# Row gathers issued after the squares, and exponentials divided by their sums before the transposes, in a fused attention and mixture-of-experts kernel

## The edit

On POOL the token numbers of unit i+2 are copied at the start of turn i, the squares are taken out of the norm, and the gather of unit i+2 is issued after the squares and ahead of the rest of the norm. On DVE the bias of the next queries and keys goes between the merge of the score blocks and the maxima. The exponentials are multiplied by the inverses of their sums ahead of the transposes, one half at a time, the second half ahead of the first masked weights. The transposes of the inverse sums, their copy on ACT and the multiplication after the values product are gone; the values product writes in another order, and its two halves are put together with the 0/1 column `owner`.

```diff
+            def squares(t):
                 pool.wait_ge(s["qk_biased"], t + 1)
                 nc.gpsimd.tensor_tensor(sq, qkb[:, :], qkb[:, :], ALU.mult).then_inc(s["sq_ready"], 1)
+
+            def rms_norm(t, base):
                 wait("ss_ready", t + 1)
...
-            def gather(t, base):
-
-                step(nc.gpsimd.tensor_copy(toks[:, :], tok_of[:, bass.ds(t * US, US)]), base)
-                pool.sem_inc(s["pool_held"], 1)
+            def next_toks(t):
+                if not (isinstance(t, int) and t == 0):
+                    wait("xg_loaded", t * (16 * US))
+                nc.gpsimd.tensor_copy(toks[:, :], tok_of[:, bass.ds(t * US, US)]).then_inc(s["toks_ready"], 1)
+
+            def gather(t):
+                wait("toks_ready", t + 1)
...
             def turn(i, base, ahead=2):                      # POOL
                 steps[0] = 0
+                if ahead >= 2:
+                    next_toks(i + 2)
+                keys_and_x(i)
+                if ahead >= 1:
+                    squares(i + 1)
                 next_places(i)
-                keys_and_x(i)
+                if ahead >= 2:
+                    wait("gT_ps", i + 2)
+                    gather(i + 2)
                 if ahead >= 1:
                     rms_norm(i + 1, base)
                 if ahead >= 2:
                     stage(i + 2)
                 expert_rows(i)
-                if ahead >= 2:
-                    wait("gT_ps", i + 2)
-                    gather(i + 2, base)
...
-            def keep_l(t):                                   # ACT
-                act.wait_ge(s["l_ps"], t + 1)
-                copy(lT[:, :], S[:, 0, :]).then_inc(s["l_kept"], 1)
...
-            def inverse_sums(t):                             # DVE
-                dve.wait_ge(s["exp_done"], t * 2 + 2)
-                step(V.reciprocal(rl[:, :], lsum[:, :]), cur[0])
-                for eo in range(2):
-                    q = slice(eo * WIN, (eo + 1) * WIN)
-                    V.tensor_copy(rlw[q, :, :, eo, :], rl[q, :].rearrange("p (j a) -> p a j", j=HP).unsqueeze(3).to_broadcast([WIN, 4, HP, DH])
-                                  ).then_inc(s["rlw_ready"], 1)
+            def divide(t, half):
+                dve.wait_ge(s["exp_done"], t * 2 + half + 1)
+                n = slice(half * NU // 2, (half + 1) * NU // 2)
+                step(V.reciprocal(rl[:, n], lsum[:, n]), cur[0])
+                ex = e_sb[:, half * NP // 2:(half + 1) * NP // 2, :, :].rearrange("p u a k -> p (u a) k")
+                V.tensor_tensor(ex, ex, rl[:, n].unsqueeze(2).to_broadcast([P, NU // 2, WIN]), ALU.mult).then_inc(s["e_scaled"], 1)
...
             def attention_rows(t):
                 dve.wait_ge(s["pv_ps"], t + 1)
-                dve.wait_ge(s["l_kept"], t + 1)
-                step(V.tensor_tensor(lT[:, :].rearrange("p (a c) -> p a c", a=2), S[:, 2:4, 0:D],
-                                     lT[:, :].rearrange("p (a c) -> p a c", a=2), ALU.mult), cur[0])
-                pv4 = lT[:, :].rearrange("p (a g e q) -> p g a e q", a=2, g=DC, e=2)
-                V.tensor_tensor(at[:, :].rearrange("p (g a q) -> p g a q", g=DC, a=2),
-                                pv4[:, :, :, 0, :], pv4[:, :, :, 1, :], ALU.add).then_inc(s["at_ready"], 1)
+                pv = S[:, 2:4, 0:D].rearrange("p a (e r) -> p a e r", e=2)
+                rows = at[:, :].rearrange("p (a r) -> p a r", a=2)
+                step(V.tensor_scalar(rows, pv[:, :, 0, :], owner[:, 0:1], None, ALU.mult), cur[0])
+                V.scalar_tensor_tensor(rows, pv[:, :, 1, :], owner[:, 1:2], rows, ALU.mult, ALU.add).then_inc(s["at_ready"], 1)
...
             def turn(e, i, last, ahead=2):                   # DVE
                 steps[0] = 0
+                merge_blocks(i)
+                if ahead >= 1:
+                    bias_qk(i + 1)
                 maxima(i)
-                if ahead >= 1:
-                    bias_qk(i + 1)
...
                     square_sums(i + 1)
+                divide(i, 0)
                 expert_evicted(i)
+                divide(i, 1)
                 weights_low(i)
-                inverse_sums(i)
                 weights_high(i)
...
             def transpose_exp(t, half):                      # PE
-                pe.wait_ge(s["exp_done"], t * 2 + half + 1)
+                pe.wait_ge(s["e_scaled"], t * 2 + half + 1)
...
-                    hidden(i + 1, 1, 0, HIDDEN // 2)
-                transpose_sums(i)
-                if ahead >= 1:
-                    hidden(i + 1, 1, HIDDEN // 2, HIDDEN)
+                    hidden(i + 1, 1)
                 values_product(i)
```

More of the change, by code:

```diff
@@ L110, in attention_and_experts @@
         warm = sb("warm", [P, 1])
-        rlw = sb("rlw", [P, 4, HP, 2, DH])
         aTh, aTl = sb("aTh", [P, DC, P], F32R), sb("aTl", [P, DC, P], F32R)
@@ L200, in attention_and_experts @@
             gap_ready gap_exp wtop_ready xs_ready xT_ps xT_ready qk_ps qk_biased sq_ready ss_ready qw_ready
-            qkn_ready v_ps v_ready qkT_ps khalo_ready q_kept k_kept s_ps max_ready
-            exp_done pT_ps pT_low pT_high rlw_ready l_ps l_kept pv_ps at_ready aTh_ready aT_ready o_ps acc_done xres_loaded
+            qkn_ready v_ps v_ready qkT_ps khalo_ready q_kept k_kept s_ps merged max_ready
+            exp_done pT_ps pT_low pT_high e_scaled pv_ps at_ready aTh_ready aT_ready o_ps acc_done xres_loaded
             xres_ready xg_loaded gT_ps gTh_ready gT_ready h_ps h_evicted h_split y_ps y_evicted y_stored
-            y_free gathered0 gathered1 gathered2 gathered3 combined stored0 stored1 stored2
+            toks_ready y_free gathered0 gathered1 gathered2 gathered3 combined stored0 stored1 stored2
             stored3""".split()
@@ L391, in stage @@
                 nc.gpsimd.tensor_copy(xs[:, :], xn_all[:, bass.ds(t, 1), :]).then_inc(s["xs_ready"], 1)
-            def rms_norm(t, base):
+            def squares(t):
                 pool.wait_ge(s["qk_biased"], t + 1)
                 nc.gpsimd.tensor_tensor(sq, qkb[:, :], qkb[:, :], ALU.mult).then_inc(s["sq_ready"], 1)
+            def rms_norm(t, base):
                 wait("ss_ready", t + 1)
@@ L423, in _ @@
             steps[0] = 0
-            gather(0, base0)
+            next_toks(0)
+            gather(0)
+            squares(0)
+            next_toks(1)
             rms_norm(0, base0)
             wait("gT_ps", 1)
-            gather(1, base0)
-            base0 += 4
+            gather(1)
+            base0 += 2
             def expert_rows(u):
@@ L457, in turn @@
                 expert_rows(i)
-                if ahead >= 2:
-                    wait("gT_ps", i + 2)
-                    gather(i + 2, base)
             turn(0, base0)
             with pool.Fori(1, NT - 2) as i:
-                turn(i, base0 + i * 3)
-            base0 += (NT - 2) * 3
+                turn(i, base0 + i * 2)
+            base0 += (NT - 2) * 2
             turn(NT - 2, base0, ahead=1)
@@ L553, in exponentials @@
                     jj, ag = u // 4, u % 4
+                    of = (jj * DC + ag % DC) * 2 + ag // DC
                     ex = nc.scalar.activation(e_sb[:, jj * DC + ag % DC, ag // DC, :], S[:, jj, ag * P:ag * P + WIN], ACT.Exp,
-                                              bias=nmax[:, u:u + 1], accum_out=lsum[:, u:u + 1])
+                                              bias=nmax[:, u:u + 1], accum_out=lsum[:, of:of + 1])
                     if u % (NU // 2) == NU // 2 - 1:
                         ex.then_inc(s["exp_done"], 1)
-            def keep_l(t):
-                act.wait_ge(s["l_ps"], t + 1)
-                copy(lT[:, :], S[:, 0, :]).then_inc(s["l_kept"], 1)
             def attention_hi(t):
                 act.wait_ge(s["at_ready"], t + 1)
-                copy(aTh[:, :, :].rearrange("p c t -> p (c t)"), at[:, :]).then_inc(s["aTh_ready"], 1)
+                copy(aTh[:, :, :].rearrange("p c (a q) -> p c a q", a=2), at[:, :].rearrange("p (a c q) -> p c a q", a=2, c=DC)).then_inc(s["aTh_ready"], 1)
             def turn(e, i, last, ahead=1):
@@ L576, in turn @@
                     gelu(i + 1, 0)
-                keep_l(i)
                 if ahead:
@@ L618, in _ @@
             V.memset(kT[:, :, :], 0.0)
-            V.memset(rlw[:, :, :, :, :], 0.0)
             def statistics(g):
@@ L797, in _, with merge_blocks, maxima @@
             PER = 1 + 1 + 1 + 1 + 1
-            def maxima(t):
+            blocks = S[:, :, :].rearrange("p j (u k) -> p (j u) k", k=P)
+            def merge_blocks(t):
                 dve.wait_ge(s["s_ps"], t + 1)
                 dve.sem_inc(s["dve_held"], 1)
[L801 to L805, removed]
+                V.copy_predicated(blocks[:, :, 0:WIN], later[:, :].bitcast(I32).unsqueeze(1).to_broadcast([P, NU, WIN]),
+                                  blocks[:, :, WIN:P]).then_inc(s["merged"], 1)
+            def maxima(t):
+                dve.wait_ge(s["merged"], t + 1)
```

(24 more changed lines are left out.)

## The program it belongs to

```python
xn = _layernorm(x)                                  # (8, 1024, 256)
x = x + attn(xn) + ffn(xn)

# attn: E, H, W = 256, 16, 64; D = 16
q, k, v = (xn @ w + b, split into H heads of D)
q = _rmsnorm(q, qn_w); k = _rmsnorm(k, kn_w)
scores = einsum('bhqd,bhkd->bhqk', q, k) / sqrt(D)
invalid = (col > row) | (row - col >= W)
scores = where(invalid, -inf, scores)
...                                                 # a term that is constant along a row
attn = softmax(scores); out = (attn @ v) @ wo + bo

# ffn: Ne, FF, TOP_K = 8, 1024, 2; the (token, expert) rows sorted by expert, cut in 8 equal chunks
h = gelu(einsum('ecd,edf->ecf', chunks, W1), approximate=False)
eo = einsum('ecf,efd->ecd', h, W2)
out = zeros.at[rev].add(eo * sw[:, None])
```

## The kernel as it stood

| what | value |
|---|---|
| time, median of 3 runs | 1528.26 us (1526.94 to 1533.6) |
| profiled execution, its own time | 1517.97 us |
| profiled execution, span of the trace | 1516.2 us |
| PE busy (matmul) | 1329.7 us, 88% |
| DVE busy | 1156.1 us, 76% |
| ACT busy | 993.1 us, 66% |
| POOL busy | 988.1 us, 65% |
| mean granted TensorE clock | 0.953 of full speed |

### Its profile

How to read it: one execution, slowest core, us unless ns; L and a number is a source line. 1 busy time by engine, 2 the same in 40 slices (tenths; PEclk the granted TensorE clock), 3 DMA queues, 4 the chain that set the end, 5 groups by cost and what they waited for, 6 DMA issues and landing times.

```text
span 1516.2 us, 42875 instructions
## 1 busy us (share of the span) xinstructions
PE 1329.7 (88%) x15407; PEld 1229.6 (81%) x15408; DVE 1156.1 (76%) x2075; ACT 993.1 (66%) x3191; POOL 988.1 (65%) x925
## 2 busy tenths in 40 slices
PE   6758999999999999899999999999999999999910
PEld 6637998899888998889889988888888989898900
DVE  7686777877778777777787777877687777777788
ACT  4546776777677776677676777667677767676610
POOL 6306777677777776777667776777766776677600
PEclk9868999999999999999999999999999999999965
DMA  9601001111110111101110002111111111111089
GB/s 299 216 17 47 29 31 56 63 35 35 62 53 27 35 35 62 55 28 31 62 62 31 29 30 86 35 35 35 55 52 35 35 62 48 32 35 35 29 307 365
DMA packets 68556, 102.66 MB, mean 68 GB/s; under 512 B 7592, under 2 KB 50096, under 8 KB 68528
## 3 DMA queue, kind: packets, MB, share of 16 engines
q1 hardware_dynamic: 47536, 60.33, 11.7%
q0 software_dynamic: 12288, 33.57, 7.0%
q10 hardware_dynamic: 8704, 8.39, 1.6%
HBM read 68.71 MB, written 33.55 MB: 67 GB/s over the span
## 4 chain that ended last, share of the span: by engine, by line
PE 34%; issue 26%; DVE 18%; DMA 11%; POOL 9%; POOLq 1%; DVEq 1%; SPq 1%; ACT 1%; ACTq 0%
PE ffn_ps L1083 12%; PE hidden_ps L1031 9%; DMA xy<-normed_rows,toks 7%; POOL expert_rows L434 4%; DMA out_dram<-raw 3%; DVE scores_ps L802 3%; PE scores_ps L1111 3%; DVE hl L728 2%; PE attn_ps L931 2%; PE scores_ps L1090 2%; POOL sq L396 2%; PE hidden_ps L1017 1%; DVE qkb L690 1%; DVE ss L694 1%; DVE scratch L755 1%
## 5 line engine op out<-in xcount | busy, mean ns | idle before, releaser
L399 POOL TENSOR_TENSOR rms<-rms,minus_half 128x32 f32<-128x32 f32 x64 | 349.3, 5458 | 5.3
L1031 PE MATMUL hidden_ps<-gTh,w1h 128*128 128x256 f32 x1024 | 309.3, 302 | 1.5 <-issue 1.5
L554 ACT ACTIVATE scratch<-scores_ps,nmax 128x64 f32<-128x64 f32 x1024 | 303.6, 355 | 8.9 <-DVE nmax L804 8.4
L1083 PE MATMUL ffn_ps<-w2h,hh 128*128 128x256 f32 x1024 | 294.8, 288 | 0.0
L1083 PE MATMUL ffn_ps<-w2h,hl 128*128 128x256 f32 x1024 | 288.9, 282 | 0.0
L1083 PE MATMUL ffn_ps<-w2l,hh 128*128 128x256 f32 x1024 | 288.8, 282 | 0.0
L1031 PE MATMUL hidden_ps<-gTl,w1h 128*128 128x256 f32 x1024 | 287.0, 280 | 0.0
L1031 PE MATMUL hidden_ps<-gTh,w1l 128*128 128x256 f32 x1024 | 286.5, 280 | 0.0
L530 ACT ACTIVATE hf<-hidden_ps 128x512 f32<-128x512 f32 x256 | 152.6, 596 | 170.7 <-PE hidden_ps L1031 163.6
L554 ACT ACTIVATION_READ_ACCUMULATOR scratch<-scores_ps,nmax 128x1 f32 x1024 | 254.6, 249 | 0.0
L1031 PEld LDWEIGHTS hidden_ps<-gTh,w1h 128*128 128x128 f32 x1024 | 193.7, 189 | 14.4 <-issue 14.4
(11 more groups left out here) (179 smaller groups left out, 3099.1 us busy)
## 6 DMA issues: line engine op xcount, KB each, us to landing
raw<-in_L_ffn_W_dram SPq DMA_DIRECT2D x32, 512.0 KB, 3.5
xn_all<-in_L_attn_x_dram SPq DMA_DIRECT2D x16, 512.0 KB, 8.8
normed_rows<-xn_all SPq DMA_DIRECT2D x16, 512.0 KB, 6.6
xres<-in_L_attn_x_dram SPq DMA_DIRECT2D x64, 128.0 KB
side<-expert_rows SPq DMA_DIRECT2D x16, 512.0 KB, 5.6
out_dram<-raw ACTq DMA_DIRECT2D x32, 256.0 KB, 6.0
hf<-expert_rows SPq DMA_DIRECT2D x8, 512.0 KB, 5.7
xy<-expert_rows SPq DMA_DIRECT2D x8, 512.0 KB, 5.8
```

The lines of the kernel that those rows point to most:

```text
L399: step(nc.gpsimd.tensor_tensor(rms[:, :], rms[:, :], minus_half[:, :].to_broadcast([P, 2 * H]), ALU.pow), base)
L554: ex = nc.scalar.activation(e_sb[:, jj * DC + ag % DC, ag // DC, :], S[:, jj, ag * P:ag * P + WIN], ACT.Exp, bias=nmax[:, u:u + 1], accum_ ...
L1031: return MM(HB[:, q % 2, (f % 2) * UNIT:(f % 2 + 1) * UNIT], (w1h, w1l, w1h)[k][:, c, f * P:(f + 1) * P], (gTh, gTh, gTl)[k][:, c, :], sta ...
L1083: last = MM(FM[:, n * D:(n + 1) * D], h[:, c, rows], w[:, c, :], start=(c == 0 and k == 0), stop=(c == FCH - 1 and k == 2))
```

## A guess before measuring

The prediction took the loop as bound by a ring through all engines: 0.8 us a turn gained less 0.2 lost, times 62 turns, about 37 us, so 1528 becomes 1491 us, 8 times in 10 between 1465 and 1520.

## On the chip

Faster: a run takes 2.8% less time than it did.

| | before | after |
|---|---|---|
| time, median | 1527.6 us (1521.28 to 1533.6, 4 runs) | 1481.92 us (1481.24 to 1482.12, 4 runs) |
| ratio | | 0.9722, 95% interval 0.9686 to 0.9759 |
| profiled execution, its own time | 1517.97 us | 1481.24 us |
| span of the trace | 1516.2 us | 1479.5 us |
| mean granted TensorE clock | 0.953 | 0.952 |

What follows compares the result with a forecast made beforehand.

Steps and rivals of the forecast that it cites:

- the ring: Loop of waits through all engines, not one of them, predicted to bound the kernel's turn; the gather was to leave it.
- The gather out of the ring: Gather issued some 10 us earlier, landing long before TensorE's transposes of the gathered rows; about 0.8 us a turn back.
- The norm behind the gather starts later: POOL's norm starts later, bias comes about 1.2 us earlier; normed queries and staged tile expected just in time, no price given.
- The other side: DVE's and POOL's longer lists outweigh the gather's gain, net 0.3 us a turn, 1547 us; slower by over 0.5%: 0.09.
- Taking four transposes off TensorE is no gain: 0.48 us off TensorE before the values product, not counted: DVE's list grows 0.1 to 0.2 us and TensorE waits there.
- The sum: Gather's 0.8 less 0.2 is 0.6 us a turn, times 62 turns about 37 us: 1528 becomes 1491 us.
- a loss of 0.2 for the scaling: DVE's list up to the second masked weights, with a reciprocal and a scaling added, gets 0.1 to 0.2 us longer.

Runs made afterwards that it cites:

- the scaling put back: Kernel before with the gather's new place and the bias ahead of the maxima, inverse sums still transposed and multiplied in behind the values product: 1481.71 us, ratio 0.9745.

## Looking back

### Why the prediction was right

The prediction was 1491 us, between 1465 and 1520; measured were 1481.92 us. The main cause of the 45.7 us: the gather leaves the ring that sets the turn, and the bias, moved ahead of the maxima, pays for the gather's new place in front of the norm. Neither does it alone: one loses 0.7%, the other gains 0.7%, and together they gain 2.6%. Against the kernel before, the gather's new place alone took 1530.55 us (ratio 1.0067), the bias alone 1507.04 us (0.9927), both together 1481.71 us (0.9745), and both with the scaling of the exponentials 1481.92 us (0.9722).

- *The gather out of the ring, about 0.8 us a turn.* Right as a wait: TensorE's idle time ahead of the transposes of gathered rows fell from 0.88 to 0.14 us a turn. Too large as a gain: with the bias already ahead of the maxima the gather's move took the loop from 20.52 to 20.09 us a turn, 0.43 us, and without the earlier bias it made the kernel slower. Nor is the gain even: plain turns became only 0.26 us shorter, the step into an expert's last turn 3.0 us (22.5 to 19.5 us) and the one behind a change of expert 1.6 us. Into the last turn the gather's transfer ran beside 1 MB of weight loads and stood on the chain with 4.3 to 5.3 us instead of 2.7; behind the change DVE's splitting of the new weights had made POOL's list late. With the gather put back alone the kernel took 1504.84 us and the step into the last turn 22.2 us.
- *The norm behind the gather starts later, but the earlier bias makes up for it.* Right, and far heavier than its half sentence without a price: with the bias put back behind the maxima the changed kernel took 1545.31 us, 1.6% slower than the kernel before. TensorE then waited about 1.3 us a turn for the staged tile, the next tokens that POOL copies for it behind the norm, and the turn was the 20.5 us of the ring from the squares over two gathers, the power and the staging to TensorE and back. What costs is the gather's place in front of the norm: put behind the staging and ahead of the scatter, with the bias still behind the maxima, it gave 1464.69 us, ratio 0.9626. The prediction also left out both ends of the bias's move: alone, with the gather at the end, it was worth 0.19 us a turn (20.71 to 20.52), and in the changed kernel the bias stands on the chain ahead of the maxima and the exponentials with 0.6 us.
- *The other side: both lists get longer, TensorE waits for the second masked weights and for the staged tile, 1547 us.* Half of this happened once the bias was put back, at 1545.31 us: the wait for the staged tile came, the one for the masked weights did not grow (14.2 and 15.0 us of TensorE's matmul time lost there, with the bias put back and in the changed kernel). That the times are so near is chance.
- *Taking four transposes off TensorE is no gain, as DVE's list to the values product grows and TensorE waits there instead.* Right that it is no gain: with transposes and late multiplication put back, and the other two parts kept, the kernel took 1481.71 us, the same as with the scaling, though TensorE was busy 22.7 us longer. TensorE does wait instead, but more for the scaled exponentials ahead of their transposes (31.0 us in 58 turns, 10.1 without the scaling), which the prediction did not name, than ahead of the values product (25.1, and 7.6 without it). DVE's list did not grow as was taken: a scaling and a reciprocal enter with 0.89 us, two copies and a reciprocal leave with 0.87.
- *The sum, 0.8 less 0.2 us a turn, 37 us.* The profiled loops went from 20.71 to 20.04 us a turn (1304.6 and 1262.4 us between the first DVE operations of the first and of the last of 64 turns, over 63), 0.67 us. The runs give it as 0.19 us for the bias alone, 0.43 for the gather's place on top, and 0.05, which is nothing beyond the spread of the runs, for the scaling. So the gather's 0.8 was taken almost twice too large, and the bias's gain, put at nothing, and a loss of 0.2 for the scaling that did not come made up for it. That the total came within 10 us is in part luck.

### What to carry to other kernels

When work moves within the in-order list of one engine, price both ends: what no longer waits for it, and whatever now stands behind it in the list; a move that frees one wait can lengthen a ring elsewhere, and the edit that repairs that ring can be worth more than the move. An idle time per turn that is a mean over a whole loop should be opened by the kind of turn first, since here about two thirds of it stood in two turns of eight, each with a reason of its own. Of the three places tried for the gather the middle one gave the shortest time, 1464.69 us: behind the work on the ring, and still early enough to land in time.

### What the runs showed of the hardware

The power on POOL, 128x32, took the same 5.46 us in every turn of the kernel before and with the scaling put back; in the changed kernel most took 5.85, and with the gather behind the staging 5.99. The duration (ns, smallest, median and largest) in the kernel before:

```profile
L399 POOL TENSOR_TENSOR rms<-rms,minus_half x64: 5454/5458/5467, 115.9 to 1421.2; 128x32 f32<-128x32 f32 x64
```

in the changed kernel:

```profile
L399 POOL TENSOR_TENSOR rms<-rms,minus_half x64: 5454/5846/5897, 121.1 to 1382.0; 128x32 f32<-128x32 f32 x64
```

and in the one with the gather behind the staging:

```profile
L399 POOL TENSOR_TENSOR rms<-rms,minus_half x64: 5459/5992/6001, 117.3 to 1363.9; 128x32 f32<-128x32 f32 x64
```

The timeline of the changed kernel shows what it meets, DVE's scaling of the exponentials: that of the first half in a plain turn, and that of the second half at a change of expert:

```profile
721.49 0.69 DVE L835 TENSOR_TENSOR scratch<-scratch,rl 128x512 f32<-128x512 f32 x1
...
721.66 5.84 POOL L399 TENSOR_TENSOR rms<-rms,minus_half 128x32 f32<-128x32 f32 x1
...
762.77 5.46 POOL L399 TENSOR_TENSOR rms<-rms,minus_half 128x32 f32<-128x32 f32 x1
...
763.14 0.69 DVE L835 TENSOR_TENSOR scratch<-scratch,rl 128x512 f32<-128x512 f32 x1
```

In the plain turn the power begins 0.52 us before the scaling ends and takes 0.38 us longer. With the gather behind the staging they overlap by 0.67 us (810.37 to 811.04) and the power takes 0.53 us longer: both times 0.14 us less than the overlap, as if POOL stood still until DVE was done. In these traces only the start counts. At the change of expert the second scaling begins 0.37 us after the power, lies wholly inside it, and the power takes its 5.46 us; the same holds with the gather put back at the end, where the first scaling begins about 1.1 us after the power in most turns and the power's median is 5.46 us. The scaling itself takes 0.69 us either way. The Trainium skill, "SBUF — State Buffer", section "Who interferes with whom", says that a DVE instruction with two inputs in SBUF contends with a GpSimd instruction that reads SBUF; these traces agree where the DVE instruction came first, and show no loss where it came second. So the scaling, which reads the exponentials and the inverse sums from SBUF, also lengthens the norm's list a little, and that is a price that no row of before could show. No run isolated what these 0.4 us are worth.

A similar meeting is seen at a change of expert in the changed kernel, where DVE splits weights (POOL's timeline):

```profile
757.69 1.24 POOL L447 COPY places<-place 128x2 int32 x1
759.09 1.85 POOL L419 DMA_INDIRECT xy<-normed_rows,toks  x1 [0.15 <-issue]
```

In plain turns these take 0.18 and 1.03 us. DVE's two splits ran from 757.68 to 760.03 us. With the gather in front of the norm this is on the way to the staged tile. In each of three pairs of kernels that differ in the gather's place alone, the step with the new weights is longer with the gather in front of the norm than with it at the end: 24.0 against 22.9 us, 24.1 against 22.4 and 25.0 against 23.2. How much of that is the lengthened issue was not tried apart.
